# Row hats of two taps on ScalarE, row distances of seven taps on GpSimd, the silu table behind y's copy, one more wait on GpSimd

## The chip, the cores and the metric

The kernel runs on all 8 cores of one Trainium2 chip. Each core has its own engines: TensorE (PE in the rows), VectorE (DVE), ScalarE (ACT), GpSimd (POOL) and the DMA queues of SyncE (SP) and ScalarE. Every core computes one of the 8 images and shares nothing with the others. The metric is the device time in microseconds of the slowest core, as the median of several runs.

## What is computed

A block of two layers on x of shape (8, 64, 16, 16): a deformable convolution with attention over nine taps, then a mixture of 16 experts of which a gate picks two per token. Cut to what matters:

```python
off  = conv2d(ln_c(x), w_off, b_off).reshape(B, G, KK, 2, H, W)      # G = 8 groups, KK = 9 taps
attn = softmax(conv2d(ln_c(x), w_attn, b_attn).reshape(B, G, KK, H, W), axis=2)
py, px = base_y + off[:, :, :, 0], base_x + off[:, :, :, 1]
samp = bilinear_sample(ln_c(x) by groups, py, px)
x = x + einsum('bgnkhw,bgkhw,ognk->bohw', samp, attn, wt) + b_out
t = tokens(x)                                    # (8, 256, 64)
y = ln_t(t)
dispatch = top-2 of softmax(y @ gate_w + gate_b), normalised
hidden = silu(y @ w1[e]) * (y @ w2[e])           # 16 experts, hidden width 128
out = t + sum_e dispatch[e] * (hidden @ w3[e])
```

## The kernel before

A core holds its 256 tokens as two tiles (j = 0 and 1) of 128 tokens on the partitions. The 9 taps of both tiles make 18 units, two of them a group (9 groups, n). Bilinear sampling is done as matmuls. The weight of image row r for a sample is the hat max(0, 1 - |row - r|), that of column c the hat of its column distance. Rows are looked at in windows of 4, so a sample has 4 row weights and 16 column weights.

**Row steps** (`rows`, VectorE, by chunk: "a" is taps 0 and 1 of tile 0, "b" its other seven taps, "c" all nine of tile 1): `beyond` (which window), `count`, `trow` (row inside the window), `drow` (distance to the 4 rows). For "a" VectorE goes on itself with `arow` and `hrow`, which make the negated hat. For "b" and "c" ScalarE does it with Abs and Relu (`row_weights` of the ScalarE block, L796 and L798). VectorE's own `row_weights` (L521) then multiplies with the softmax share. The semaphore `s_rows[c]` counts the steps.

**Softmax steps** (`soft`): `amax`, `ash` (VectorE), `exponentials` (ScalarE), `asum`, `arec`, `ashare` (VectorE).

**Column steps**: the distances come from VectorE for the first taps (`first_columns`) and from GpSimd for the rest (`col_distances`, L362). ScalarE does Abs (`abs_columns`, L850) and Relu (`hat_columns`, L858). `copy_centres` on ScalarE copies tile 1's column positions for GpSimd.

**Groups**: `build` (L287) multiplies row and column weights, on VectorE for groups 0 and 1 and on GpSimd for 2 to 8. TensorE transposes the result (`transposes`, L1000; `split_transposes`, L1013 from group 4 on), ScalarE copies it out of PSUM (`evacuate` by unit, L823; `evacuate_group`, L816), TensorE multiplies it with the image windows (`window_products`, L1032). Then `first_window` (L806 on ScalarE from group 4 on) and `pick` (L588, VectorE) choose the window's result.

**Tail**: `tail_transposes`, `tail`, `tail_conv` make the convolution's output, `residual_norm` the second norm, `y_transpose` and `y_first` (L839, ScalarE) the tokens by channel, `gate_logits` (L1077) and `route` the top two. The experts run in nine steps q: `hidden` (L1095, TensorE), `gate_hidden` (L919, Silu on ScalarE), `hidden` on VectorE (L697, the product), `expert_out` (L1110, TensorE), and `scale_experts` or `add_experts` (VectorE) with `add_scaled` and `sum_total` (GpSimd), which sum over the experts. Steps 0 to 3 are tile 0, steps 4 to 8 tile 1. `merge_base` (L735) takes GpSimd's sum of tile 1 into VectorE's last partial sums.

Each engine runs its instructions strictly in the order in which its block of the program writes them; that order is written out by hand and the semaphores hold an instruction, and all behind it on its engine, until its inputs are there. ScalarE's function table is changed once, from the one with Abs, Relu, Exp and Copy to the one with Silu; `silu_warm` is a Silu of one column that brings the load forward.

Of the kernel before, what the change touches and what calls it, by code (L numbers as in the profile page):

```python
# [19 lines left out]
ALU = mybir.AluOpType  # L20
# [4 lines left out]
P = 128  # L25
B, C, H, W = 8, 64, 16, 16
G, CG, KK = 8, 8, 9
# [33 lines left out]

CHUNKS = {"a": (0, 0, 2 * G), "b": (0, 2 * G, SAMPLES), "c": (1, 0, SAMPLES)}
# [35 lines left out]
def block_kernel(nc, x_tokens, w_pos, w_xl, positions, small, w_out, gate, gate_bias, w1, w2, w3, out):  # L98
    with ExitStack() as ctx:
# [44 lines left out]
        wcount = sb("wcount", [P, TILES, SAMPLES])  # L144
        hrow = sb("hrow", [P, TILES, SAMPLES, ROWS])
# [183 lines left out]
        def _(pool):  # L329
# [60 lines left out]

            pool.wait_ge(s_cst, 16)
            col_distances(0, 1)
            col_distances(0, 2)
# [11 lines left out]
            def add_scaled(q):  # L405

                j = EXPERT_STEPS[q][0]
                pool.wait_ge(s_acc, expert_reads(q + 1))
                pool.wait_ge(s_total, {1: 0, 2: 2, 3: 3, 5: 5}[q])
                nc.gpsimd.tensor_tensor(total[:, j], total[:, j], scaled[q % 2][:], ALU.add).then_inc(s_total, 1)  # L410
# [32 lines left out]
        def _(dve):  # L443
# [31 lines left out]
            def rows(c, step):  # L475
# [14 lines left out]
                if step == "trow":  # L490
                    dve.wait_ge(done, ROWS_OF["count"])
                    nc.vector.scalar_tensor_tensor(trow, wcount[:, j, lo:hi], -float(STEP), pos, ALU.mult,
# [6 lines left out]
                if step == "arow":  # L499
                    dve.wait_ge(done, ROWS_OF["drow"])  # L500
                    nc.vector.scalar_tensor_tensor(hrow[:, j, lo:hi], hrow[:, j, lo:hi], -1.0, hrow[:, j, lo:hi],
                                                   ALU.mult, ALU.max).then_inc(done, 1)
                if step == "hrow":
                    dve.wait_ge(done, ROWS_OF["arow"])
                    nc.vector.tensor_scalar(hrow[:, j, lo:hi], hrow[:, j, lo:hi], 1.0, 1.0, ALU.min,
                                            ALU.subtract).then_inc(done, 1)

            def row_weights(piece):
# [9 lines left out]
                else:  # L518
# [3 lines left out]
                    row_factors(first, last), hrow[:, j, lo:hi], -1.0 if c == "a" else 1.0,  # L522
# [131 lines left out]
            for step in ("beyond", "count", "trow", "drow", "arow", "hrow"):  # L654
                rows("a", step)
            first_columns()
            soft(0, "amax")
            soft(0, "ash")
            for step in ("beyond", "count", "trow", "drow"):
                rows("b", step)  # L660
# [8 lines left out]
            soft(1, "amax")  # L669
            soft(1, "ash")  # L670
# [535 lines left out]
```

## Time and profile before

| | |
|---|---|
| median of 3 runs | 57.2 us (57.05 to 57.65) |
| the profiled execution | 57.02 us, its slowest core's span 54.9 us |
| spans of the eight cores | 54.5 to 54.9 us |
| granted clock of TensorE, by core | 0.984 to 0.995 of full speed |
| busy share of the span: TensorE / its weight loads | 87% / 74% |
| VectorE / ScalarE / GpSimd | 75% / 53% / 52% |
| GpSimd's idle time ahead of add_residual(1) and add_scaled(5) | 0.89 and 0.55 us |
| the chain that ended last | TensorE 62%, VectorE 14%, ScalarE 13%, issue 5% |

The span runs from the first to the last instruction of a core; 2.1 us of the 57.02 lie outside it. Busy shares are means over stages with different limits. The chain follows the work that ended last back to what released it, step by step, so a stretch of it names the engine whose speed or order counted there.

### The profile page before, as it was taken

To read this page: it belongs to the slowest core of one execution; us is meant where nothing else is said; L and a number is where in the kernel's file an instruction comes from. 1 tells how busy PE (TensorE), PEld (TensorE's weight loads), DVE (VectorE), ACT (ScalarE), POOL (GpSimd) and SP (SyncE) were. 2 spreads that over 40 slices of the span, in tenths; PEclk is the share of its full clock that TensorE was granted. 3 is DMA by queue.
4 is the path that set the end of the run, shared out by engine and by line. 5 is a ranking of instruction groups with operands and counts; after the bars stand their busy time and mean duration, and the time that the engine had idled before them with its cause. 6 is when DMAs were issued, how large, how long until landed. Compare 5 with 4: busy or idle time off the path is not lost.

```text
span 54.9 us, 2128 instructions; the slowest of 8 cores (54.5 to 54.9 us)
## 1 busy us (share of the span) xinstructions
PE 47.8 (87%) x848; PEld 40.8 (74%) x848; DVE 41.1 (75%) x148; ACT 29.1 (53%) x64; POOL 28.4 (52%) x43
## 2 busy tenths in 40 slices
PE   2999799979797999999999997799999999699500
PEld 1677599946776989898989985796988988578300
DVE  3854659998999689784671858969977999996860
ACT  0350402889999999945878389159043144212200
POOL 4339000929999799999990030030032674628200
PEclk9999999999999999999999999999999999999995
DMA  0593176999910000000000000000000000010001
GB/s 0 100 154 147 67 96 191 221 224 215 322 19 7 12 0 0 0 12 0 0 0 18 0 0 0 0 12 0 0 0 6 12 0 0 0 24 0 0 0 24
DMA packets 1553, 2.58 MB, mean 47 GB/s; under 512 B 772, under 2 KB 1160, under 8 KB 1416
## 3 DMA queue, kind: packets, MB, share of 16 engines
q1 hardware_dynamic: 1248, 2.07, 15.8%
q10 hardware_dynamic: 296, 0.39, 4.6%
q8 instruction: 6, 0.10, 0.8%
q14 instruction: 3, 0.02, 0.2%
HBM read 2.39 MB, written 0.07 MB: 45 GB/s over the span
## 4 chain that ended last, share of the span: by engine, by line
PE 62%; DVE 14%; ACT 13%; issue 5%; DVEq 0%
PE banks L1032 19%; PE banks L1095 12%; PE banks L935 8%; PE banks L1013 6%; PE banks L1000 5%; PE banks L1110 5%; ACT silu L919 3%; PE banks L1065 3%; ACT L910 2%; ACT wgt_t L823 2%; PE banks L962 2%; DVE partial L728 2%; DVE hid L697 1%; PE banks L1077 1%; DVE hrow L497 1%
## 5 line engine op out<-in xcount | busy, mean ns | idle before, releaser
L287 POOL TENSOR_TENSOR wgt<-wrow,hcol 128x1024 f32<-128x1024 f32 x7 | 13.3, 1931 | 0.4 <-DVE wrow L521 0.4
L588 DVE COPY_PREDICATED samp<-beyond,banks 128x128 f32<-128x128 uint32 x36 | 10.8, 303 | 3.6 <-ACT samp L806 2.6
L1032 PE MATMUL banks<-win,wgt_t 128*64 128x80 f32 x288 | 11.9, 236 | 0.3 <-ACT wgt_t L823 0.3
L1032 PEld LDWEIGHTS banks<-win,wgt_t 128*64 128x64 f32 x288 | 10.6, 137 | 1.4 <-issue 0.7
L919 ACT ACTIVATE silu<-banks 128x512 f32<-128x512 f32 (+1 forms) x9 | 5.0, 550 | 10.7 <-PE banks L1095 10.7
L1095 PE MATMUL banks<-y_ch,w12s 64*128 64x128 f32 x128 | 9.4, 284 | 0.0
L1095 PEld LDWEIGHTS banks<-y_ch,w12s 64*128 64x128 f32 x128 | 7.9, 187 | 0.4
L935 PE MATMUL banks<-warm 128*128 128x256 bf16 x30 | 6.1, 372 | 1.1 <-DVE warm L444 1.1
L362 POOL TENSOR_TENSOR hcol<-px,cst 128x384 f32<-128x384 f32 (+1 forms) x5 | 4.3, 882 | 4.9 <-DVE px L560 3.9
L697 DVE TENSOR_TENSOR hid<-silu,banks 128x512 f32<-128x512 f32 (+1 forms) x9 | 5.6, 625 | 1.6 <-ACT silu L919 1.5
L1110 PE MATMUL banks<-w3s,hid 128*64 128x64 f32 x128 | 5.7, 229 | 1.1 <-DVE hid L697 1.1
L816 ACT ACTIVATE wgt_t<-banks 128x512 f32<-128x512 f32 x10 | 5.4, 594 | 2.3 <-PE banks L1013 2.3
L1110 PEld LDWEIGHTS banks<-w3s,hid 128*64 128x64 f32 x128 | 4.5, 137 | 2.3 <-DVE hid L697 1.6
L935 PEld LDWEIGHTS banks<-warm 128*128 128x128 bf16 x30 | 3.8, 133 | 2.5 <-DVE warm L444 1.1
L1000 PE MATMUL banks<-ident,wgt 128*128 128x128 f32 x32 | 4.6, 281 | 0.7 <-DVE wgt L287 0.4
L383 POOL TENSOR_TENSOR rstd<-var_eps,minus_half 128x1 f32<-128x1 f32 x2 | 1.1, 550 | 6.9 <-DVE var_eps L608 6.9
L1000 PEld LDWEIGHTS banks<-ident,wgt 128*128 128x128 f32 x32 | 3.4, 140 | 1.6 <-DVE wgt L287 0.8
L410 POOL TENSOR_TENSOR total<-total,scaled 128x256 f32<-128x256 f32 x4 | 2.9, 727 | 3.1 <-DVE scaled L710 3.1
L850 ACT ACTIVATE hcol<-hcol 128x384 f32<-128x384 f32 (+2 forms) x6 | 3.1, 520 | 2.6 <-DVE hcol L558 2.6
L823 ACT ACTIVATE wgt_t<-banks 128x512 f32<-128x512 f32 x8 | 4.3, 588 | 0.1
L1013 PE MATMUL banks<-ident,wgt 64*128 64x64 f32 x80 | 3.6, 228 | 0.0
L1013 PEld LDWEIGHTS banks<-ident,wgt 64*128 64x128 f32 x80 | 3.0, 138 | 0.6 <-issue 0.2
(110 smaller groups left out, 69.7 us busy)
## 6 DMA issues: line engine op xcount, KB each, us to landing
w12s<-in_w SPq DMA_DIRECT2D x2, 512.0 KB, 6.3
w3s<-in_w SPq DMA_DIRECT2D x1, 512.0 KB, 8.6
wxl<-in_w_xl ACTq DMA_DIRECT2D x1, 360.0 KB, 4.7
wp<-in_w_pos SPq DMA_DIRECT2D x1, 180.0 KB, 2.6
wo<-in_w_out SPq DMA_DIRECT2D x1, 160.0 KB, 6.8
x_tok<-in_x SPq DMA_DIRECT2D x1, 64.0 KB, 1.9
out_tokens<-result SPq DMA_DIRECT2D x2, 32.0 KB, 1.5
cst<-in_small ACTq DMA_DIRECT2D x1, 20.0 KB, 2.1
```

What stands on the lines that cost most here:

```text
L287: return eng.tensor_tensor(wgt[n % WGT_BUFS][:, lo:hi], row_factors(units[0], units[-1] + 1).unsqueeze(3).broadcast_to(shape), hcol[:, s, ...
L588: nc.vector.copy_predicated(samp[:, 2 * n:2 * n + 2].rearrange("p u g c -> p (u g) c"), past[:, 2 * G * n:2 * G * (n + 1), v - 1].unsqueez ...
L697: nc.vector.tensor_tensor(hid[q % 2][:, 0:width], silu[q % 2][:, 0:width], banks[:, H2_BANK + q % 2, 0:width], ALU.mult).then_inc(s_hid, 1)
L816: nc.scalar.activation(wgt_t[:, first:first + 2, :, tokens], banks[:, TR_BANK + h, :] .rearrange("p (u a t) -> p u a t", u=2, a=PAIRS), AC ...
L823: nc.scalar.activation(wgt_t[:, u % EVAC_BUFS], banks[:, TR_BANK + u % 2, :] .rearrange("p (a t) -> p a t", a=PAIRS), ACT.Copy).then_inc(s ...
L919: nc.scalar.activation(silu[q % 2][:, 0:width], banks[:, H1_BANK + q % 2, 0:width], ACT.Silu).then_inc(s_silu, 1)
L935: nc.tensor.matmul(banks[:, MM_BANK, 0:2 * P], warm[:, 0:P], warm[:, 0:2 * P], start=True, stop=True)
L1000: last = nc.tensor.transpose(banks[:, TR_BANK + u % 2, P * a:P * (a + 1)], wgt[n % WGT_BUFS][:, g:g + 2].rearrange("p g r w -> p (g r w)") ...
L1013: last = nc.tensor.transpose(banks[:, TR_BANK + h, col:col + C], wgt[n % WGT_BUFS][tokens, g:g + 2] .rearrange("p g r w -> p (g r w)"), id ...
L1032: last = nc.tensor.matmul(slots[half, :, 0:CW], wgt_t[:, u % EVAC_BUFS, a, half], win[:, a], start=True, stop=True)
L1095: last = nc.tensor.matmul(banks[:, bank + q % 2, P * i:P * (i + 1)], w12[rows, first + i, :], y_ch[rows, j], start=True, stop=True)
L1110: last = nc.tensor.matmul(banks[half, EO_BANK + q % 2, C * i:C * (i + 1)], hid[q % 2][:, tokens], w3s[:, first + i, :], start=True, stop=True)
```

## The change

It has four parts. (1) The last two row steps of chunk "a", `arow` and `hrow`, go from VectorE to ScalarE, as the first thing that ScalarE's `row_weights` does. The sign with which VectorE multiplied that chunk goes with them. (2) The `drow` step of chunk "b" goes from VectorE to GpSimd (`row_distances`), between its first two column distances. `trow` of that chunk is written to SBUF (`trow_b`) where it was in PSUM. (3) The steps of the row chains and softmax chains on VectorE alternate, and ScalarE's list of hats, exponentials, copies and evacuations is reordered. (4) In the tail `silu_warm`, and with it the table load, moves from behind `first_window(7)` to behind `y_first(0)`, and GpSimd's `add_scaled(3)` waits for tile 1's `disp` too (the last step of `route`).

```diff
+POOL_CHUNK = "b"
...
+            def row_distances(c):
+
+                j, lo, hi = CHUNKS[c]
+                shape = [P, hi - lo, ROWS]
+                pool.wait_ge(s_rows[c], ROWS_OF["trow"])
+                nc.gpsimd.tensor_tensor(hrow[:, j, lo:hi], trow_b[:].unsqueeze(2).broadcast_to(shape),
+                                        row_no.unsqueeze(1).broadcast_to(shape), ALU.subtract).then_inc(s_rows[c], 1)
+
             pool.wait_ge(s_cst, 16)
             col_distances(0, 1)
+            row_distances(POOL_CHUNK)
             col_distances(0, 2)
...
                 pool.wait_ge(s_total, {1: 0, 2: 2, 3: 3, 5: 5}[q])
+                if q == 3:
+                    pool.wait_ge(s_route[1], ROUTE["disp"])
                 nc.gpsimd.tensor_tensor(total[:, j], total[:, j], scaled[q % 2][:], ALU.add).then_inc(s_total, 1)
...
+                    if c == POOL_CHUNK:
+                        trow = trow_b[:]
                     nc.vector.scalar_tensor_tensor(trow, wcount[:, j, lo:hi], -float(STEP), pos, ALU.mult,
...
-                    row_factors(first, last), hrow[:, j, lo:hi], -1.0 if c == "a" else 1.0,
+                    row_factors(first, last), hrow[:, j, lo:hi], 1.0,
...
+            row_weights("a")
             abs_columns(0, 0)
...
-                if n == 7:
-
-                    nc.scalar.activation(silu_warm[:], cst[:, 0:1], ACT.Silu)
                 if n == 8:
                     y_first(0)
+
+                    nc.scalar.activation(silu_warm[:], cst[:, 0:1], ACT.Silu)
```

What the reordering does is seen in the order of instructions. VectorE, from chunk a's `drow` to the first `row_weights`, before (L485 `beyond`, L489 `count`, L492 `trow`, L497 `drow`, L534 and L537 `amax` and `ash`):

```order
L497 TENSOR_TENSOR hrow<-banks,cst 128x64
L501 SCALAR_TENSOR_TENSOR hrow<-hrow 128x64
L505 TENSOR_SCALAR hrow<-hrow 128x64
L558 TENSOR_TENSOR hcol<-banks,cst 128x256
L560 COPY px<-banks 128x72
L534 TENSOR_REDUCE amax<-banks 128x8
L537 TENSOR_TENSOR ash<-banks,amax 128x72
L485 TENSOR_TENSOR beyond<-banks,cst 128x224
L489 TENSOR_REDUCE wcount<-beyond 128x56
L492 SCALAR_TENSOR_TENSOR banks<-wcount,banks 128x56
L497 TENSOR_TENSOR hrow<-banks,cst 128x224
L521 SCALAR_TENSOR_TENSOR banks<-hrow,banks 128x64
```

The same place of the changed kernel, where line numbers are some 10 higher:

```order
L512 TENSOR_TENSOR hrow<-banks,cst 128x64
L498 TENSOR_TENSOR beyond<-banks,cst 128x224
L564 TENSOR_TENSOR hcol<-banks,cst 128x256
L566 COPY px<-banks 128x72
L540 TENSOR_REDUCE amax<-banks 128x8
L502 TENSOR_REDUCE wcount<-beyond 128x56
L543 TENSOR_TENSOR ash<-banks,amax 128x72
L507 SCALAR_TENSOR_TENSOR trow_b<-wcount,banks 128x56
L527 SCALAR_TENSOR_TENSOR banks<-hrow,banks 128x64
```

Three instructions have left this stretch, and chunk b's `beyond` and `count` stand ahead of `ash`, where they stood behind it.

ScalarE, from chunk b's row hats to the evacuation of unit 3, before (L850 and L858 are column hats, L823 the evacuations, L789 the exponentials of tile 1; the first `L823 ... x2` is units 0 and 1):

```order
L796 ACTIVATE hrow<-hrow 128x224
L798 ACTIVATE hrow<-hrow 128x224
L873 ACTIVATE px<-banks 128x72
L850 ACTIVATE hcol<-hcol 128x512
L858 ACTIVATE hcol<-hcol 128x512
L823 ACTIVATE wgt_t<-banks 128x512 x2
L850 ACTIVATE hcol<-hcol 128x384
L858 ACTIVATE hcol<-hcol 128x384
L850 ACTIVATE hcol<-hcol 128x384
L789 ACTIVATE banks<-ash 128x72
L823 ACTIVATE wgt_t<-banks 128x512 x2
```

The same place of the changed kernel (the Abs of 512 and `copy_centres` stand ahead of it now, behind the window copies):

```order
L806 ACTIVATE hrow<-hrow 128x224
L808 ACTIVATE hrow<-hrow 128x224
L833 ACTIVATE wgt_t<-banks 128x512
L868 ACTIVATE hcol<-hcol 128x512
L833 ACTIVATE wgt_t<-banks 128x512
L860 ACTIVATE hcol<-hcol 128x384
L868 ACTIVATE hcol<-hcol 128x384
L833 ACTIVATE wgt_t<-banks 128x512
L799 ACTIVATE banks<-ash 128x72
L860 ACTIVATE hcol<-hcol 128x384
L833 ACTIVATE wgt_t<-banks 128x512
```

Unit 0's evacuation has moved ahead of the Relu of 512, and units 2 and 3, which were evacuated one behind the other, now have tile 1's exponentials and an Abs of 384 between them.

ScalarE from `evacuate_group(8)` to the first experts, before (L806 `first_window`, L839 `y_first`, L919 the experts' Silu):

```order
L816 ACTIVATE wgt_t<-banks 128x8x64 x2
L806 ACTIVATE samp<-banks 128x128
L910 ACT_TABLE_LOAD
L910 ACTIVATE silu_warm<-cst 128x1
L806 ACTIVATE samp<-banks 128x128
L839 ACTIVATE y_ch<-banks 128x128
L919 ACTIVATE silu<-banks 128x512 x2
```

The same place of the changed kernel:

```order
L826 ACTIVATE wgt_t<-banks 128x8x64 x2
L816 ACTIVATE samp<-banks 128x128 x2
L849 ACTIVATE y_ch<-banks 128x128
L922 ACT_TABLE_LOAD
L922 ACTIVATE silu_warm<-cst 128x1
L929 ACTIVATE silu<-banks 128x512 x2
```

The load and the one-column Silu have passed the last `first_window` and `y_first(0)` and stand right ahead of the first expert's Silu.

## Rows read from the trace of the kernel before

**Rows 1.** The chain that ended last: start us, us, engine, tensor, line, instructions.

```profile
13.93 1.33 PE banks L1032 x32
15.26 0.60 PE banks L1000 x4
...
17.74 1.26 PE banks L1032 x32
...
49.31 0.61 PE banks L1110 x16
...
51.38 0.23 DVE partial L735
```

**Rows 2.** ScalarE in order of time, 11 to 20 us: start, us, instruction.

```profile
11.05 0.39 ACT L796 ACTIVATE hrow<-hrow 128x224 f32<-128x224 f32 x1 [0.18 <-DVE hrow L497]
...
12.67 0.63 ACT L858 ACTIVATE hcol<-hcol 128x512 f32<-128x512 f32 x1
13.21 1.07 ACT L823 ACTIVATE wgt_t<-banks 128x512 f32<-128x512 f32 x2
...
15.15 0.51 ACT L850 ACTIVATE hcol<-hcol 128x384 f32<-128x384 f32 x1
...
15.88 1.09 ACT L823 ACTIVATE wgt_t<-banks 128x512 f32<-128x512 f32 x2
...
18.09 1.07 ACT L823 ACTIVATE wgt_t<-banks 128x512 f32<-128x512 f32 x2
```

**Rows 3.** VectorE in order of time, 9 to 15 us: start, us, instruction.

```profile
9.54 0.38 DVE L485 TENSOR_TENSOR beyond<-banks,cst 128x224 f32<-128x224 f32 x1
...
11.19 1.29 DVE L287 TENSOR_TENSOR wgt<-banks,hcol 128x512 f32<-128x512 f32 x2
...
13.67 1.23 DVE L287 TENSOR_TENSOR wgt<-banks,hcol 128x1024 f32<-128x1024 f32 x1
```

**Rows 4.** GpSimd: its second column distances and first_shares, in order of time.

```profile
10.38 0.84 POOL L362 TENSOR_TENSOR hcol<-px,cst 128x384 f32<-128x384 f32 x1
...
24.57 0.41 POOL L376 TENSOR_TENSOR samp<-samp,arec 128x128 f32<-128x128 f32 x1
```

**Rows 5.** ScalarE in order of time, 32 to 37 us.

```profile
32.60 1.28 ACT L910 ACT_TABLE_LOAD   x1
33.89 0.20 ACT L910 ACTIVATE silu_warm<-cst 128x1 f32<-128x1 f32 x1
...
34.16 0.27 ACT L839 ACTIVATE y_ch<-banks 128x128 f32<-128x128 f32 x1
35.91 0.60 ACT L919 ACTIVATE silu<-banks 128x512 f32<-128x512 f32 x1 [1.48 <-PE banks L1095]
```

**Rows 6.** VectorE in order of time: picks of groups 7 and 8, four each.

```profile
33.16 2.49 DVE L588 COPY_PREDICATED samp<-beyond,banks 128x128 f32<-128x128 uint32 x8
```

**Rows 7.** TensorE in order of time: y's transpose, tile 0.

```profile
33.53 0.33 PE L1071 MATMUL banks<-ident,y_tok 128*128 128x128 f32 x1
```

**Rows 8.** VectorE's route steps of tile 0 (37.88) and tile 1 (46.04), and hid(5).

```profile
37.88 0.16 DVE L643 TENSOR_TENSOR gp<-gexp,gp 128x1 f32<-128x1 f32 x1
...
38.48 0.18 DVE L651 TENSOR_TENSOR disp<-hotp 128x16 f32<-128x16 f32 x1
...
46.04 0.53 DVE L643 TENSOR_TENSOR gp<-gexp,gp 128x1 f32<-128x1 f32 x1
...
47.16 0.17 DVE L651 TENSOR_TENSOR disp<-hotp 128x16 f32<-128x16 f32 x1
47.25 0.68 DVE L697 TENSOR_TENSOR hid<-silu,banks 128x512 f32<-128x512 f32 x1
```

**Rows 9.** GpSimd's add_scaled(3) and the last sum of tile 1, in order of time.

```profile
45.83 0.72 POOL L410 TENSOR_TENSOR total<-total,scaled 128x256 f32<-128x256 f32 x1 [0.88 <-DVE scaled L710]
...
50.62 0.32 POOL L426 TENSOR_TENSOR base<-pair_sum 128x64 f32<-128x64 f32 x1
```

**Rows 10.** ScalarE's Silu of step 6, in order of time.

```profile
47.50 0.60 ACT L919 ACTIVATE silu<-banks 128x512 f32<-128x512 f32 x1 [1.11 <-PE banks L1095]
```

More of the change, by code:

```diff
@@ L144, in block_kernel @@
         wcount = sb("wcount", [P, TILES, SAMPLES])
+        trow_b = sb("trow_b", [P, SAMPLES - 2 * G])
         hrow = sb("hrow", [P, TILES, SAMPLES, ROWS])
@@ L498, in rows @@
                                             row_no.unsqueeze(1).broadcast_to(shape), ALU.subtract).then_inc(done, 1)
[L499 to L506, printed above, removed]
             def row_weights(piece):
@@ L653, in _ @@
             route_steps = list(ROUTE.value)
-            for step in ("beyond", "count", "trow", "drow", "arow", "hrow"):
+            for step in ("beyond", "count", "trow", "drow"):
                 rows("a", step)
+            rows("b", "beyond")
             first_columns()
             soft(0, "amax")
+            rows("b", "count")
             soft(0, "ash")
-            for step in ("beyond", "count", "trow", "drow"):
-                rows("b", step)
+            rows("b", "trow")
             row_weights(0)
@@ L669, in _ @@
             soft(1, "amax")
+            rows("c", "beyond")
             soft(1, "ash")
-            for step in ("beyond", "count", "trow", "drow"):
+            for step in ("count", "trow"):
                 rows("c", step)
-            for step in ("asum", "arec", "ashare"):
-                soft(1, step)
+            soft(1, "asum")
+            rows("c", "drow")
+            soft(1, "arec")
             first_window(0)
+            soft(1, "ashare")
             row_weights(3)
@@ L878, in _ @@
             copy_windows()
+            abs_columns(0, 1)
+            copy_centres()
             row_weights("b")
-            copy_centres()
-            abs_columns(0, 1)
+            evacuate(0)
             hat_columns(0, 1)
-            evacuate(0)
             evacuate(1)
@@ L886, in _ @@
             hat_columns(0, 2)
+            evacuate(2)
+            exponentials(1)
             abs_columns(1, 0)
-            exponentials(1)
-            evacuate(2)
             evacuate(3)
+            row_weights("c")
             hat_columns(1, 0)
-            row_weights("c")
             for n in range(1, GROUPS):
```

## The prediction

> **What bounds the kernel now.** I read the chain that ended last first, then each engine in order of time around its turns. The reader is to see three stretches. From 13.93 to 17.74 the chain alternates between TensorE and ScalarE: window(0) starts when ScalarE has evacuated unit 0, window(1) when it has evacuated unit 3 [rows 1, 2]. ScalarE has hardly a gap there: between 11.05 and 18.09 its pieces follow each other, and only the row hats at 11.05 waited, 0.18 us, for VectorE [rows 2]. From window(1) at 17.74 the chain stays on TensorE almost without idle time up to y. Then ScalarE holds it: the table load and the one-column Silu stand ahead of the last window copy and y's copy [rows 5]. Last, near 46, VectorE's route steps hold hid(5), for which TensorE waits [rows 8]. So the change touches three places that set the end, and each is worked out by itself. Times of the changed kernel below are estimates made from these rows.
>
> **The front, ScalarE's new order.** Two rules of joining are read off the rows: an instruction that needs nothing of the one ahead starts about 0.09 before its end, one that does need it about 0.03 after.
>
> VectorE: arow and hrow leave, chunk b's beyond and count (0.38 each, [rows 3]) go ahead of ash. The two pairs of steps nearly cancel, because alternating chains overlap where dependent steps left gaps; I take ash 0.05 later (bounds: 0.05 earlier to 0.3 later). What this buys is behind it: chunk b's drow (0.39) and the steps that row_weights(0) queued behind are out of the way, so the first build starts when the exponentials and the first column hats are done, near 10.30 against 11.19 [rows 3]. TensorE's first transposes then stand behind its own warming matmuls, not behind VectorE, and are through by the time ScalarE gets to evacuation 0.
>
> GpSimd: 224 elements of subtraction, not in the trace. The 384 elements of the column distances, 24 rows of 16, took 0.84 [rows 4]. By element the 224 would cost 0.49; by inner row, of which they have 56 of 4, 1.96. first_shares, 128 elements in 16 rows of 8, took 0.41 [rows 4]: by row it would have been 0.56, by element 0.28. A line through both by elements gives 0.57, which I take as the nearer. They stand from about 10.25 (the second distances began at 10.38 and now follow the first 0.15 earlier) to 10.8, and ScalarE wants them near 11.5, behind the Abs of 512 and the copy of centres: covered, with 0.7 us to spare. The distances behind them on GpSimd come half a microsecond later than they else would, but still before ScalarE's Abs of them, and group 2's build waits for the Relu of 512 anyway.
>
> ScalarE: the two new hats of 64 columns fall into the idle time ahead of the first column hats and cost nothing. The window copies ended at 10.87, where the idle 0.18 ahead of 11.05 begins [rows 2], and now near 10.92. Then, by the durations in the rows, Abs of 512 (0.62), copy of centres (0.23), two row hats (0.39 each), evacuation 0 (0.58, from 12.21), Relu of 512 (0.63, ends 13.31), evacuation 1 (0.58, ends 13.81), Abs and Relu of 384 (0.52 each) end at 14.77. Before, that same work ended at 15.24. TensorE's window(0) gets its second unit at 13.95 and ends near 14.60. VectorE's build(1) waits for the Relu at 13.31, lasts 1.23 [rows 3] and ends at 14.57. So transposes of unit 2 start near 14.63, against 15.26 [rows 1]: 0.63 us won.
>
> It is given back at the next step. Evacuation 2 now stands ahead of work that it need not wait for: ScalarE is through at 14.77 and idles until unit 2's transposes end, 15.25. Evacuation 2 runs 15.27 to 15.86, then the exponentials (0.21) and the Abs of 384 (0.51, [rows 2]), which were done ahead of it before, and evacuation 3 ends at 16.91. Before, two evacuations in a row ended at 16.97 [rows 2]. Window(1) came 0.77 us after that end, so it comes near 17.68, against 17.74. ScalarE reaches evacuation 4 at the same 18.05 to 18.09, so evacuations 4 to 7 are where they were, and TensorE, which runs without a gap from here, keeps only **0.05 us** (bounds: 0.15 lost to 0.6 won, the last if the exponentials and the Abs cost evacuation 3 nothing).
>
> **y's copy ahead of the table load.** The load and its Silu take ScalarE from 32.60 to about 34.00, then come first_window(8) and y's copy, 34.16 to 34.43 [rows 5]. y's transpose, behind the window matmuls of group 8, runs from 33.53 to 33.86 [rows 7]. Without the load in front, first_window(8) runs from about 33.64, y's copy from 33.90 to 34.17: 0.26 earlier. hidden(0) needs pick(7) as well, which ends about 34.40, half way through the eight picks [rows 6]; with y's copy at 34.17 the gate's matmuls are through at the same moment, so both limits meet and the 0.26 stands. The load is then hidden behind hidden(0): 34.19 plus 1.28 is 35.47, and 0.11 into silu_warm the next instruction may start [rows 5], at 35.59. The first experts' Silu, at 35.91 before, is wanted at 35.65. Cover left: 0.06 us. What follows to step 4 hangs on TensorE and ScalarE in turn and moves along. **0.26 us** won (bounds: 0.15 to 0.28).
>
> **GpSimd's new wait.** In tile 1 the step p1 (gp), a product of two SBUF columns, took 0.53 us, in tile 0 0.16 [rows 8]. In tile 1 it stands beside add_scaled(3), which runs from 45.83 to 46.55 [rows 9], and p1 ends at 46.57: it was held until GpSimd was through. The steps up to disp took 1.12 us from p1's start, in tile 0 0.60. With add_scaled(3) behind disp the difference of 0.52 goes, and hid(5) starts near 46.73 instead of 47.25, expert_out(5) at 47.46 right behind hidden(6). The full 0.52 doesn't reach the end: hid(6) waits for the Silu of step 6, which ends at 48.10 [rows 10] and hasn't moved. It starts at 48.13, expert_out(6) follows near 48.86 to 48.90 where it stood at 49.24 to 49.31 [rows 1], and from there all moves by about **0.40 us** (bounds: 0, if p1 is held by something else, to 0.5).
>
> Behind the new wait on GpSimd stand sum_total(0) with tile 0's store, add_residual(1), add_scaled(5) and sum_total(1), for which merge_base waits. add_scaled(3) comes near 46.9 instead of 45.83 [rows 9], 1.07 later, but GpSimd stood idle for 0.89 and 0.55 us ahead of the residual and of add_scaled(5), waiting for VectorE: 1.44, which takes it up. add_scaled(5) still waits for scaled(5) alone, which comes about 0.05 earlier, so the last sum ends near 50.9 (50.94 in [rows 9]), and merge_base, at 51.38 before [rows 1], wants it at 50.98. Cover left: 0.1 us. Tile 0's store goes out a microsecond later, still well ahead of the last one.
>
> **The sum.** 0.05 + 0.26 + 0.40 = 0.71 us off the profiled execution's 57.02 is 56.31. That execution lies 0.18 under the median of 57.2, at the lower end of the three runs; I put the median at 56.4.
>
> **The rivals.**
> (a) The front pays after all. If evacuation 3 isn't held by the work that now precedes it, window(1) comes 0.55 us earlier, and the builds on GpSimd, which also move up by about 0.45, let it through: 55.8. Against it: ScalarE's list is one queue, and evacuations 4 to 7 stand behind the same total of work.
> (b) GpSimd's wait frees nothing, since p1 was slow for another reason or the moved additions hold VectorE elsewhere: 57.02 - 0.31 = 56.7. Against it: p1's end follows add_scaled(3)'s end by 0.02.
> (c) The row distances cost GpSimd by inner row, 1.96 us. From 1.25 us on they hold ScalarE's row hats, and all behind them up to window(1): 0.7 us later, so 57.02 + 0.7 - 0.66, 57.05, no change.
> (d) Slower: the table load costs more than its own 1.28 us where an instruction waits right behind it. In its old place silu_warm followed at once, so the rows speak against this. With a second stretch of 1.28 the first experts' Silu would start at 36.85 instead of 35.91; it decides from 0.06 us on. 57.02 + 0.94 - 0.45 = 57.5.
>
> The Trainium skill, "ScalarE: Activation LUTs", What ACT_TABLE_LOAD costs, puts a switch at a load of 1283 ns and a drain of some 1380 ns, 2.66 us in all. The load in this trace agrees, 1.28 us; the drain isn't seen at this place, since silu_warm starts 0.01 us after the load [rows 5]. By that rule the sum would be (d)'s.
>
> **How the numbers follow.** The forecast, all three terms within their likely sizes, 56.1 to 56.7: 0.72. (a) 0.08, (b) 0.08, (c) 0.06, (d) 0.06. A measurement of this kernel can tell about 1% from no change, here 0.57 us. The forecast's gain is 0.7 with an uncertainty of about 0.2, so some four fifths of its 0.72 lie beyond 1%: 0.56, and with (a) 0.64 faster. (d) and a little of (c) make 0.06 slower, the rest, 0.30, is within 1%. The range of 8 in 10 takes the forecast with most of (a) and (b): 55.8 to 56.9.
>
> **What would show it.** In the changed kernel's profile: the first build near 10.30; transposes of unit 2 near 14.63; ScalarE idle for half a microsecond ahead of evacuation 2, and evacuation 3 ending near 16.9; window(1) within 0.15 of 17.68. The table load right behind y's copy, and no wait of the first Silu for it. p1 of tile 1 in about 0.16 us, and TensorE's wait ahead of expert_out(5) gone. The prediction is wrong if window(1) comes before 17.4 or after 17.9, if the first Silu starts after the load rather than after hidden(0), or if merge_base waits for GpSimd.

## The result, and the profile after

The change made the kernel slower: 57.64 us against 57.2, a ratio of 1.0075 with a 95% interval of 1.0055 to 1.0095. The forecast was 56.4. Medians are over all runs; the ratios leave out the runs with a die at a lower clock and those more than 1.5% above the fastest of their kernel.

"Work" below is the stretch on one core from the start of chunk a's `beyond` (VectorE, tile 0) to the end of the last `result`; the profile gives both. It differs by some 0.03 us between most cores of one kernel. The two profiled executions split like this:

| us | before | changed |
|---|---|---|
| first instruction of the work starts | 7.30 | 7.46 |
| work | 45.55 | 45.50 |
| last result to the end of the span | 2.08 | 2.64 |
| outside the span | 2.09 | 1.78 |
| profiled execution | 57.02 | 57.38 |

So of the 0.71 us forecast hardly 0.05 arrived in the work, and from the last result to the end of the run 0.25 was lost: 0.56 more inside the span, 0.31 less outside it. The chain that ended last, changed kernel, core 2 (start us, us, what):

```profile
13.81 1.24 DVE wgt L289
15.05 0.04 issue
15.10 0.67 PE banks L1010 x4
15.77 0.02 issue
15.79 0.60 ACT wgt_t L833
16.39 0.12 ACT banks L799
16.51 0.44 ACT hcol L860
16.95 0.50 ACT wgt_t L833
17.44 0.14 issue
17.58 0.63 PE banks L1010 x4
18.21 1.26 PE banks L1042 x32
...
34.63 0.51 DVE samp L594 x2
35.14 0.05 issue
35.19 2.07 PE banks L1105 x32
...
49.35 0.69 PE banks L1120 x16
...
51.48 0.23 DVE partial L745
```

This core began its work 0.16 us later than the one of [rows 1], so subtract 0.16. Window(1) then starts at 18.05 against 17.74 in [rows 1]: the front lost 0.31. Ahead of hidden(0) the chain now runs over VectorE's picks, not over ScalarE. `expert_out(6)`, the last line but one, starts at 49.19, against 49.24 to 49.31 before: by then the front's loss has been won back.

ScalarE in order of time, changed kernel, core 2, answering to [rows 2]:

```profile
10.45 0.62 ACT L877 ACTIVATE win<-banks 64x160 f32<-64x160 f32 x2
11.10 0.63 ACT L860 ACTIVATE hcol<-hcol 128x512 f32<-128x512 f32 x1
11.75 0.23 ACT L883 ACTIVATE px<-banks 128x72 f32<-128x72 f32 x1
11.88 0.38 ACT L806 ACTIVATE hrow<-hrow 128x224 f32<-128x224 f32 x1
12.29 0.39 ACT L808 ACTIVATE hrow<-hrow 128x224 f32<-128x224 f32 x1
12.59 0.58 ACT L833 ACTIVATE wgt_t<-banks 128x512 f32<-128x512 f32 x1
13.06 0.62 ACT L868 ACTIVATE hcol<-hcol 128x512 f32<-128x512 f32 x1
...
15.79 0.60 ACT L833 ACTIVATE wgt_t<-banks 128x512 f32<-128x512 f32 x1 [0.65 <-PE banks L1010]
16.28 0.23 ACT L799 ACTIVATE banks<-ash 128x72 f32<-128x72 f32 x1
16.43 0.51 ACT L860 ACTIVATE hcol<-hcol 128x384 f32<-128x384 f32 x1
16.85 0.59 ACT L833 ACTIVATE wgt_t<-banks 128x512 f32<-128x512 f32 x1
```

The idle time ahead of evacuation 2 and the two instructions between it and evacuation 3 are there as forecast. But the list reaches evacuation 0 at 12.43 (with the 0.16 off) instead of 12.21.

The end, changed kernel. What SyncE's queue waited for at the last store, first on core 1, then on core 2 (us in total, times, longest):

```profile
SPq L100 <- DMA out_tokens<-result: 1.1, 1, 1.1
```

```profile
SPq L100 <- DMA out_tokens<-result: 1.9, 1, 1.9
```

And the DMA engines from 50 to 56 us on core 1, in 40 slices of 0.15 us (bytes are put down to the slice in which a packet starts; 16 KB of instructions read 109 GB/s):

```profile
GB/s 128 27 0 0 0 0 109 0 0 0 0 0 0 0 0 0 0 0 0 0 0 0 0 0 5 145 67 2 0 0 0 0 0 0 0 0 0 0 0 0
...
q8 instruction: 1, 0.02, 1.3%
...
out_tokens<-result SPq DMA_DIRECT2D x1, 32.0 KB, 1.5
```

The same on core 2:

```profile
GB/s 161 58 0 0 0 0 0 0 0 0 0 0 0 0 0 0 0 0 0 0 109 0 0 0 0 58 144 3 12 2 0 0 0 0 0 0 0 0 0 0
...
q8 instruction: 1, 0.02, 1.0%
...
out_tokens<-result SPq DMA_DIRECT2D x1, 32.0 KB, 2.2
```

Queue 8 brings TensorE's instructions, 16 KB at a time: instructions added on TensorE alone move its packets, as the shifts below show. On core 1 the last of these packets starts in the slice at 50.9, two microseconds ahead of the last result (52.91). On core 2 it starts in the slice at 53.0, just after the result (52.96), when the store is being issued; it lasts 0.96 us, and the store lands 2.2 us after its issue instead of 1.5. In the twenty traces of this study, 160 cores, six have such a packet starting within 0.3 us behind the last result: those six need 2.5 to 2.9 us from the result to the end of the span, the other 154 need 1.86 to 2.08. What counts is where the packet ends. On the eleven cores where it ends 0.38 to 1.36 us behind the last result, the span ends 1.50 to 1.57 us after the packet; on all others it ends 1.86 to 1.91 us after the result. The slowest core of the kernel before is one of the eleven: its 2.08 holds 0.2 us of the same wait. Judged by their spans, at least 35% of the cores were late by more than 0.5 us in 19 runs of the changed kernel, and every run had one; of 216 cores of the kernel before none.

### The profile page after: what moved, and what is told of

It reads as the page before. It is cut to its first block, busy times and chain, and to the rows that moved or that the text cites. A ratio compares the mean times of both kernels' runs of the same rounds, so it can differ in the third digit from the quotient of the medians.

```text
span 55.6 us, 2128 instructions; the slowest of 8 cores (54.8 to 55.6 us)
## 1 busy us (share of the span) xinstructions
PE 48.3 (87%) x848; PEld 40.9 (74%) x848; DVE 39.5 (71%) x145; ACT 29.7 (53%) x66; POOL 28.9 (52%) x44
## 4 chain that ended last, share of the span: by engine, by line
PE 57%; DVE 17%; ACT 13%; issue 4%; POOL 1%; DVEq 0%
PE banks L1105 15%; PE banks L1042 14%; PE banks L945 8%; PE banks L1120 6%; PE banks L1023 5%; DVE samp L594 5%; PE banks L1010 4%; ACT silu L929 3%; ACT wgt_t L833 3%; DVE wgt L289 2%; ACT hcol L860 2%; ACT hcol L868 2%; PE banks L972 2%; DVE partial L738 1%; PE banks L1075 1%
```

## The experiments

**One part at a time.** Three kernels make one part each; the fourth tests a first theory of the late last store.

`front_alone`: the changed kernel without the moved `silu_warm` and without GpSimd's wait. `silu_alone`: the kernel before with `silu_warm` behind `y_first(0)`. `wait_alone`: the kernel before with the wait:

```diff
+                if q == 3:
+                    pool.wait_ge(s_route[1], ROUTE["disp"])
```

`store0_held`: the kernel before with tile 0's store held back:

```diff
                     sp.wait_ge(s_sum, 2)
+                    sp.wait_ge(s_acc, expert_reads(6))
```

> The kernel before with the new front alone (row hats of chunk a on ScalarE, row distances of chunk b on GpSimd, the interleaved chains and ScalarE's new list); the silu table and GpSimd's waits as before. From chunk a's beyond to the last result the kernel before takes 45.54 us and the changed one 45.48. Theory of the trace after: the front loses 0.3 us and all else in the body stays, so 45.85, with window(1) starting 10.68 us after beyond (10.37 before). Rival, the prediction's own step: the front is worth 0.05 us, 45.5. On the end: if the late first store makes the last one slow, none is slow here, its store being early; if it is an instruction fetch that meets the store, some cores may show a slow one.

> The kernel before with the silu table behind y's copy alone. Theory of the trace after: y's copy comes 0.26 us earlier, but hidden(0) starts a quarter of a microsecond behind the last pick of group 7, as before, so the body stays at 45.54 (within 0.05). Rival, the prediction's own step: hidden(0) follows the gate's matmuls and the body falls by 0.26 to 45.28.

> The kernel before with GpSimd's one wait more alone (add_scaled(3) behind disp of tile 1). Both the prediction and the trace after expect the body 0.36 to 0.40 shorter, 45.15, with p1 of tile 1 in 0.16 us. On the end: if the late first store makes the last one slow, some cores' last store takes 0.7 us longer here, and the total gains nothing or little; if it is an instruction fetch that meets the store, that depends on where the fetch falls.

> The kernel before with one wait more on the store queue: tile 0's store goes out when step 5's scaling is done, about 1.6 us later than it did, 3.7 us ahead of the last store instead of 5.3, as in the changed kernel. The body is untouched, 45.54. If a late first store makes the last one slow, several cores take 2.6 us from the last result to the end and the total is 0.3 to 0.7 us longer; if an instruction fetch meets the last store, nothing changes, 57.2.

Beside 57.09 of the kernel before:

| | median | ratio, 95% interval | work |
|---|---|---|---|
| front_alone | 57.64 | 1.0072 [1.0037, 1.0107] | 45.85 |
| silu_alone | 57.1 | 1.0005 [0.9969, 1.0042] | 45.54 |
| wait_alone | 57.29 | 1.0011 [0.997, 1.0051] | 45.17 |
| store0_held | 57.06 | 0.9998 [0.9985, 1.0011] | 45.54 |

The work of before is 45.54. So the front costs 0.31, the silu move nothing, the wait wins 0.37; together 45.48, which is what the changed kernel has. The times of two of them show something else: front_alone lost more than its 0.31 (in five of ten runs 2.4 to 2.5 us lie outside the span; its trace names no cause, but has no last TensorE packet on four cores), and wait_alone's 0.37 was lost to the last store, late, by their spans, on 11 of 80 cores and in eight of ten runs. A late store of tile 0 is not the cause: store0_held had no late last store.

**Why the front lost, and why the silu move won nothing.** `front_runs` is front_alone with evacuations 2 and 3 in a row:

```diff
-            evacuate(2)
-            exponentials(1)
             abs_columns(1, 0)
+            exponentials(1)
+            evacuate(2)
             evacuate(3)
```

`silu_pick` is silu_alone with one pick of group 7 ahead of y (`pick` now takes a list of its four steps; that part of the edit is left out here):

```diff
-            for step in ("x1", "stats", "moments", "eps", "y"):
+            for step in ("x1", "stats", "moments", "eps"):
                 residual_norm(0, step)
-            pick(7)
+            pick(7, (1,))
+            residual_norm(0, "y")
+            pick(7, (2, 3, 4))
```

> The front alone (row hats of two taps on ScalarE, row distances of seven on GpSimd, chains interleaved; the table load and GpSimd's sums as in the kernel before), but ScalarE's list has the column hats' Abs of group 1's second part and the second exponentials ahead of evacuations 2 and 3, which then stand in a row as in the kernel before. In the front alone the time from chunk a's first row instruction on VectorE to the last result was 45.86 us, against 45.54 in the kernel before. Theory A (ScalarE's split of the two evacuations costs the time, since evacuation 3 waits 0.6 us of its own behind the exponentials): evacuation 3 ends some 0.5 us earlier and that time falls to 45.3 to 45.5, the median by 0.4 to some 57.1 us or less. Rival B (ScalarE's total work up to window(1) is the limit, whatever its order): the exponentials and the Abs stand in front instead of behind, the hats of chunk c come no earlier, the time stays within 0.1 of 45.86 and the median near 57.6 us. Rival C (the ready-ahead exponentials make evacuation 2 late): over 46.0, some 57.8 us.

> The silu move alone, with one pick of group 7 put ahead of y on VectorE, so that the chain from y's transpose to y's copy starts one pick (some 0.26 us) later and the last pick of group 7 ends one y operation later but no later for what follows. With the silu move alone y's copy came 0.26 us earlier and hidden(0) of TensorE began no earlier (27.40 us after the first row instruction in both). Theory A (hidden(0) was held by the last pick of group 7, the residual norm of y stands in front of it): y needs its operands late enough that a pick fills a wait, so the four picks end up to 0.25 us earlier, hidden(0) begins up to 0.25 earlier, and the time from first row instruction to last result falls from 45.54 to 45.3. Rival B (VectorE does not wait ahead of y; the picks end when they did and y's copy is later by a pick): the time stays at 45.54 within 0.05, or rises by up to 0.1.

front_runs: work 45.39 (one core 45.69, unexplained), median 57.02, ratio 0.9993 [0.996, 1.0025]. ScalarE there, core 5 (its work starts 0.13 us after that of [rows 2]):

```profile
15.03 0.51 ACT L858 ACTIVATE hcol<-hcol 128x384 f32<-128x384 f32 x1
15.70 0.23 ACT L797 ACTIVATE banks<-ash 128x72 f32<-128x72 f32 x1 [0.16 <-DVE ash L541]
15.87 1.07 ACT L831 ACTIVATE wgt_t<-banks 128x512 f32<-128x512 f32 x2
```

The two evacuations are through at 16.94, in the changed kernel at 17.44 (its core began 0.03 later), and the front wins 0.15 where it had lost 0.31. Theory A holds: the split cost 0.46.

silu_pick: work 45.28, 0.26 less, as theory A said. VectorE waited for GpSimd's `rstd` ahead of y; a pick fits in there. In silu_alone y's copy had come 0.27 earlier (26.58 after the start of the work instead of 26.85), yet hidden(0) stood at 27.40 in both; here it is at 27.14. The chain in silu_pick, core 0, runs over ScalarE again:

```profile
33.76 0.28 ACT samp L808
34.04 0.27 ACT y_ch L841
34.30 0.04 issue
34.35 0.39 PE banks L1078 x2
34.74 1.32 PE banks L1096 x21
```

But the kernel's median is 58.04 (ratio 1.0177 [1.0139, 1.0215]): 3.1 to 3.6 us lie outside the span. Its DMA engines, core 0, 51 to 58 us in slices of 0.175 us:

```profile
GB/s 0 0 0 0 0 0 0 0 0 0 0 0 0 0 34 151 3 0 0 0 0 0 0 0 0 0 0 0 0 47 0 0 0 0 0 94 0 0 0 0
```

The last result is at 52.70. The 94 is TensorE's last 16 KB, 4.5 us behind it; the 47 is 8 KB on another instruction queue, 14, which the kernel before fetches there too. It is read here as VectorE's, since VectorE's is the only list that the change made shorter, and the changed kernel's trace has no such packet behind the end; no run tests that alone.

**What the last instruction fetch does.** Four kernels shift TensorE's instructions by 16 (the expectation's count is wrong: it is six warming matmuls and two more, eight, each with its weight load). `wait_pad`, `after_pad`, `pad_alone`, `silu_pick_pad` are the kernel of the name with this:

```diff
-WARM = (20, 2, 4, 4)
+WARM = (20, 4, 6, 6)
...
                 if n == 8:
                     y_transpose(0)
+                    for _ in range(2):
+                        nc.tensor.matmul(banks[:, TR_BANK + 1, 0:2 * P], warm[:, 0:P], warm[:, 0:2 * P], start=True, stop=True)
```

> GpSimd's new wait alone, with 14 more warming matmuls and two more behind the first y transpose, 16 TensorE instructions that stand in idle places and feed nothing. In the wait alone the time from first row instruction to last result was 45.17 us on every core, but on 12.5% of the cores of its runs a 16 KB instruction fetch began 0.1 to 0.2 us after the last result and the last store ended 0.7 us later; 7 of 9 runs had such a core, which set the time (57.14 to 57.41; without one 56.59 and 56.74). Theory A (the fetch follows the position in TensorE's instructions, so 16 more of them ahead of it put its trigger some 16 instructions earlier in the last stage, 1 to 2 us before the last result): no core shows a late last store, the time from first row instruction to last result stays 45.17, the median falls to 56.6 to 56.7 us. Rival B (the late store comes from something else, as GpSimd's sum or the store queues, which are left as they are): an eighth of the cores stay late, the median stays at 57.2 to 57.4.

> The changed kernel whole, with the same 16 TensorE instructions more in idle places. In the changed kernel 35% of the cores of its runs had the late last store, and each run had at least one. Theory A (TensorE's instruction fetch meets the last store): no core shows it, and the median falls by 0.6 to 0.7 from 57.64, to 56.9 to 57.05 us, a little under the kernel before (57.1 to 57.2), with 45.48 us from first row instruction to last result as without the additional instructions. Rival B (something else makes the store late): a third of the cores stay late, and the median stays at 57.5 to 57.7.

> Control: the kernel before with nothing but the 16 additional TensorE instructions in idle places. Theory A (they only move the last instruction fetch): the fetch starts some 2.6 us before the last result on every core instead of 0.7 to 0.9 or not at all, the time from first row instruction to last result stays 45.54, and the median stays within 0.2 of 57.05 us, since no store of the kernel before met the fetch. Rival B (the additional matmuls themselves make the kernel faster, by the clock or otherwise, and so account for part of the 0.6 and 0.74 us that they gave the wait alone and the changed kernel): 56.5 us or less, or a time from first row instruction to last result under 45.4.

> The silu move with one pick of group 7 ahead of y, plus the 16 additional TensorE instructions. Without them this kernel took 58.04 us although its time from first row instruction to last result fell to 45.28 and its largest span to 54.6: 3.1 to 3.6 us of the time lay outside the span, against 1.8 to 2.2 elsewhere, and its trace shows the last 16 KB instruction fetch of TensorE not before the end but 4.5 us after the last result on three cores, 2.6 us after the span's end. Theory A (that late fetch is the 1.1 to 1.4 us): with the trigger 16 instructions earlier the fetch falls before the result, the part outside the span is 1.9 to 2.2 again, and the median is 56.7 to 56.9 us. Rival B (something else of that kernel, its VectorE order for one, lengthens the end): 57.9 to 58.1 again.

`best` is wait, silu move, early pick and this shift on the kernel before; `best_front` has front_runs' front as well.

> The kernel before with GpSimd's new wait, the silu move, one pick of group 7 ahead of y, and the 16 additional TensorE instructions; the front as in the kernel before. By the runs of the parts: the wait 0.37 and the pick with the silu move 0.26 less from first row instruction to last result, so 45.54 - 0.63 = 44.91 if they add, and with no late store and 2.0 us outside the span some 56.35 to 56.5 us. Rival (the pick's gain is given back at GpSimd's sums, which now end last): 45.17, 56.7 us.

> The same as best, with the front of the changed kernel as well (row hats of two taps on ScalarE, row distances of seven on GpSimd), in which ScalarE's evacuations 2 and 3 stand in a row. In that order the front alone took 45.39 against 45.54. If the parts add: 44.91 - 0.15 = 44.76 us from first row instruction to last result, and without the VectorE instruction fetch behind the end (three VectorE instructions fewer; the part outside the span was 1.8 with no such fetch) 56.0 to 56.3 us. Rival (with the front the last fetch falls elsewhere and meets a store or comes behind the end): 56.6 us or more.

| | median | ratio, 95% interval | work | last fetch against the last result, by core |
|---|---|---|---|---|
| wait_pad | 56.69 | 0.9943 [0.9917, 0.9969] | 45.17 | -2.6 to -2.4, all |
| after_pad | 56.9 | 0.997 [0.9945, 0.9994] | 45.48 | -2.6 to -2.5, one -0.75 |
| pad_alone | 57.84 | 1.0149 [1.0118, 1.0181] | 45.55 | +4.1 on two, -2.5 on one, none seen on five |
| silu_pick_pad | 57.66 | 1.0108 [1.0082, 1.0135] | 45.27 | +3.9 to +4.2 on six, none seen on two |
| best | 57.68 | 1.0114 [1.0083, 1.0145] | 44.90 | +4.5 on three, -2.6 to -0.9 on three, none seen on two |
| best_front | 57.42 | 0.999 [0.995, 1.003] | 44.73 | +0.1 and +0.2 on two, +4.1 on one, -2.6 to -2.3 on three, none seen on two |

The work adds up in every one of them. The two kernels that had late stores lost them, which is theory A. The control and silu_pick_pad fit neither of their theories: in pad_alone the shift itself put the fetch behind the end and the kernel lost 0.75 us, and in silu_pick_pad the fetch stayed there, 3.9 to 4.2 us behind the result. best missed its 56.35 to 56.5 with the fetch behind the end too, and best_front came out as its rival had it: a late store on two cores of its trace, and 3.0 to 3.3 us outside the span in seven of its eleven runs. In all five kernels whose trace shows a fetch 3.9 to 4.5 us behind the result, 2.5 to 3.2 us of the profiled execution lie outside the span; in the other fifteen it is 1.8 to 2.1, but for front_alone's 2.5. The kernel before is not free of it: in 6 of its 112 executions beside these kernels 2.8 to 3.1 us lie outside a span of the usual length, but none of them was profiled. So a fetch near the end costs in two ways, and 16 instructions don't say where it goes.

**A shift by half a fetch and by a quarter.** 120 instructions more at TensorE's start, of the same 5,120 columns:

```diff
-WARM = (20, 2, 4, 4)
+WARM = (80, 2, 4, 4)
...
-            keep_warm(WARM[0])
+            for _ in range(WARM[0]):
+                nc.tensor.matmul(banks[0:32, MM_BANK, 0:64], warm[:, 0:32], warm[:, 0:64], start=True, stop=True)
```

The kernels with 60 have 50 matmuls of 102 columns and weights of 64.

> The changed kernel with 120 TensorE instructions more ahead of all its work: the 20 warming matmuls of 256 columns at its start become 80 of 64 columns, the same 5,120 columns. Theory A (the last 16 KB instruction fetch comes at a place in TensorE's instructions, some 20 ahead of the last in the changed kernel, and one such fetch holds 256): the fetches come 120 instructions earlier in the work, the last some 5 to 6 us ahead of the last result on every core, no core has a late last store, the time from first row instruction to last result stays 45.48, and the median is 56.8 to 57.0 us. Rival B (its place is set by something else, as the 16 instructions of the first padding, which gave no such shift in the kernel before, suggest): it stays within 1 us of the last result on some cores, and the median is 57.4 or more.

> Control: the kernel before with the same 120 instructions. With 16 it took 57.84 us, 0.75 more, with its 45.54 us from first row instruction to last result unchanged, and 2.5 to 3.2 us outside the span instead of 2.1. Theory A: the last fetch 5 to 6 us ahead of the result on every core, nothing behind the end but VectorE's fetch, 2.1 us outside the span, 57.0 to 57.2 us. Rival B: fetches behind the end again, 57.6 or more.

> GpSimd's new wait alone with the same 120 instructions. Theory A: 45.17 us from first row instruction to last result, no late store, 56.6 to 56.8 us. Rival B: late stores on some cores, or fetches behind the end, 57.2 or more.

> All that shortened the time from first row instruction to last result (the front with evacuations 2 and 3 in a row, the silu move with one pick ahead of y, GpSimd's wait) with the 120 instructions in place of the 16; with 16 that time was 44.73 and the median 57.42, because on some cores the last fetch met the last store and in some runs lay behind the end. Theory A: 44.73 us as before, the last fetch 5 to 6 us ahead of the result, 1.8 us outside the span, 56.0 to 56.2 us, faster than the kernel before by 1.5% or more. Rival B: 57 us or more.

> The changed kernel with 60 TensorE instructions more ahead of all its work (50 warming matmuls of 102 columns for 20 of 256). With 120 the last instruction fetch came 5.2 to 5.9 us ahead of the last result on all cores and no store was late, but core 4 lost 0.61 us near its window(0), where TensorE stood 0.88 us without a releaser after the 212th matmul, while a 16 KB instruction fetch that had begun at 12.23 us was only just through. Theory A (both are places in TensorE's instructions): with 60 the 212th matmul falls into the wait for evacuation 3, where 0.6 us are idle anyway, and the last fetch comes some 3 to 4.5 us ahead of the result; no late store, no wait without a releaser, 45.48 us from first row instruction to last result on every core, and 56.8 to 57.0 us. Rival B (fetches are late at times wherever they fall): some cores lose 0.3 us or more again, 57.2 us.

> All that shortened the work, with 60 instructions in place of 120. Theory A: 44.73 us from first row instruction to last result on every core (with 120 one core had 44.99), the last fetch 3 to 4.5 us ahead of the result, 1.8 us outside the span, 56.0 to 56.15 us. Rival B: 56.2 us or more, cores of unequal work again.

| | median | ratio, 95% interval | work, core by core | last fetch |
|---|---|---|---|---|
| after_pad120 | 57.2 | 0.9999 [0.9965, 1.0033] | 45.5, one 46.09 | -5.9 to -5.2 |
| before_pad120 | 57.31 | 1.0048 [1.0014, 1.0082] | 45.54 to 45.59 | -6.2 to -5.7 |
| wait_pad120 | 56.93 | 0.9967 [0.9944, 0.999] | 45.18, two 45.48 and 46.05 | -5.8 to -5.0 |
| best_front120 | 56.2 | 0.9849 [0.9821, 0.9876] | 44.73, one 44.99 | -5.2 to -4.8 |
| after_pad60 | 56.85 | 0.9964 [0.9948, 0.9979] | 45.47 to 45.54 | -3.9 to -3.2 |
| best_front60 | 56.32 | 0.9901 [0.9868, 0.9935] | 44.73 to 44.81 | -3.6 to -3.5 |

With either shift the last fetch lies ahead of the result on all 48 cores and no store is late: it follows the place in TensorE's instructions. At 120 another fetch hurts: single cores lose 0.3 to 0.9 us of work (in before_pad120's trace only 0.05; its other runs have spans up to 55.7, so likely the same). That puts three of the four medians at 120 between the times of their two theories. TensorE in order of time in after_pad120, core 4:

```profile
13.48 0.53 PE L1043 MATMUL banks<-win,wgt_t 128*64 128x80 f32 x9 [0.26 <-ACT wgt_t L833]
14.89 1.05 PE L1043 MATMUL banks<-win,wgt_t 128*64 128x80 f32 x23 [0.88 <-issue]
```

Window(0) stands still for 0.88 us after nine of its 32 matmuls, and no engine released it. A 16 KB packet of queue 8 had started at 12.23, while the inputs still filled the DMA engines (busy share 1.00 from 12 to 13 us), and taken 1.30 us. The other cores bear out that its lateness is what counts: in the four traces at 120 the four cores that lose 0.26 us or more are those on which this packet starts latest, 4.1 to 5.0 us after the start of the work, against 0.6 to 4.0 on the other 28, and on three of the four TensorE stands still ahead of the same matmul. With 60 the place moves to where TensorE idles anyway, and the work is the same on all cores again, as theory A had it. after_pad60 lands on its 56.85. best_front60 misses its 56.0 to 56.15: its work is right, but in two of six runs 2.3 to 2.5 us lie outside the span, unexplained.

best_front120 is faster than both kernels: 1.5% under the kernel before, in four runs.

## Why the prediction was wrong, step by step

- **VectorE's front, GpSimd's row distances: right.** The first build starts at 10.53 here, 10.37 with the 0.16 off, against 10.30. The subtraction of 224 elements took 0.56 (0.57 by the line through both rows of [rows 4]), and nobody waits for it; rival (c) falls.
- **ScalarE's front: a wrong joining rule, and with it the sign.** The prediction let every instruction that needs nothing of the one ahead start 0.09 before its end. The Abs of 512 behind the window copies starts 0.03 after their end (11.07 to 11.10), the copy of centres 0.02 after the Abs (11.73 to 11.75): 0.23 us more over the two. That is the 0.22 by which evacuation 0 is late. Build(1) then follows the Relu by 0.13 instead of 0.03. From there the working holds, ScalarE's half microsecond of idle time and the give-back at evacuations 2 and 3 included, but shifted: "0.05" won became 0.31 lost, outside its own bounds, and window(1) at 18.05 lies past the 17.9 that the prediction had named as a sign of being wrong. The kernel before already had a seam against the rule: its copy of centres, which needs nothing of the row hats ahead, starts 0.03 after their end.

```profile
11.47 0.39 ACT L798 ACTIVATE hrow<-hrow 128x224 f32<-128x224 f32 x1
11.89 0.23 ACT L873 ACTIVATE px<-banks 128x72 f32<-128x72 f32 x1
```

  front_runs shows that the list's order, not its total, set this, so the argument against rival (a) ("one queue, the same total of work") fell too.
- **y's copy: the failing step is "both limits meet and the 0.26 stands".** The copy did come 0.27 earlier (silu_alone). But hidden(0) doesn't follow pick(7) at once, a delay that the prediction put at nothing. On core 2 the fourth and last pick of group 7 ends at 34.93:

```profile
34.63 0.30 DVE L594 COPY_PREDICATED samp<-beyond,banks 128x128 f32<-128x128 uint32 x1
```

  The matmuls start at 35.19, 0.26 later. In between the trace has two wait instructions of TensorE, from 34.97 and from 35.08, and the first weight load at 35.16. (The chain's "x2" above takes in the first pick of group 8, for which hidden(0) does not wait.) In the kernel before both limits had met already, at 27.40 after the start of the work. silu_pick moved the pick and got the 0.26; there both waits are passed while the gate's matmuls run.
- **The table load: right.** 1.28 us as in [rows 5], `silu_warm` 0.01 after it, and the first Silu waits 0.24 for hidden(0), not for the load:

```profile
34.35 0.28 ACT L849 ACTIVATE y_ch<-banks 128x128 f32<-128x128 f32 x1
34.65 1.28 ACT L922 ACT_TABLE_LOAD   x1
35.94 0.20 ACT L922 ACTIVATE silu_warm<-cst 128x1 f32<-128x1 f32 x1
36.39 0.60 ACT L929 ACTIVATE silu<-banks 128x512 f32<-128x512 f32 x1 [0.24 <-PE banks L1105]
```

- **GpSimd's wait: right, 0.37 for 0.40.** VectorE's p1 and what follows, answering to [rows 8], core 2:

```profile
46.52 0.16 DVE L649 TENSOR_TENSOR gp<-gexp,gp 128x1 f32<-128x1 f32 x1
46.59 0.49 DVE L653 TENSOR_SCALAR hotp<-cst,top_nof,gp 128x16 f32<-128x16 f32 x2
47.12 0.18 DVE L657 TENSOR_TENSOR disp<-hotp 128x16 f32<-128x16 f32 x1
47.21 0.68 DVE L707 TENSOR_TENSOR hid<-silu,banks 128x512 f32<-128x512 f32 x1
```

  and GpSimd, answering to [rows 9]:

```profile
47.46 0.73 POOL L423 TENSOR_TENSOR total<-total,scaled 128x256 f32<-128x256 f32 x1 [2.04 <-DVE disp L657]
...
51.05 0.32 POOL L439 TENSOR_TENSOR base<-pair_sum 128x64 f32<-128x64 f32 x1
```

  p1 takes 0.16 instead of 0.53 (rival (b) falls), and the last sum ends at 51.37, 0.11 ahead of merge_base: the cover forecast as 0.1. The Trainium skill, "SBUF — State Buffer", section SBUF: two separate sides, says that GpSimd and a VectorE instruction with two SBUF inputs lock each other out for a whole instruction; 0.53 beside add_scaled(3) and 0.16 without it agree.
- **The end: no step had it.** The prediction took the path from the last result to the end of the run as fixed. The late store added some 0.7 us on a core of every run, while the 8 KB packet behind the end is gone and the part outside the span is 0.31 less. after_pad60, the changed kernel without the meeting, is 0.20 under the kernel before of its own runs (56.85 against 57.05), where the changed kernel was 0.44 above: 0.64 apart.

The miss of 1.24 us is thus 0.36 in the front, 0.26 at y's copy and 0.03 at the wait; the other 0.59 lies outside the work, and the 0.64 that after_pad60 wins back shows that the meeting at the end is of that size. Rival (d)'s time, 57.5, is near the result for another reason.

What stays open: why the last fetch starts anywhere from 2.6 us before to 4.5 us behind the result when its place lies near TensorE's last instructions, why GpSimd's wait alone brings it to the store, and what lengthens the end in two runs of best_front60.

## What to carry to other kernels

Before putting a released resource on the sum, look at both limits of the next start, with the delay from the end of each to that start taken from a row, not as zero. Compare the work and the end of the run separately: a kernel whose work is 0.8 us shorter can be slower, if an instruction fetch falls on its last store or behind its end. When a small change moves the time without moving the work, shift one engine's instructions by a known number and look again.

## What the runs showed of the hardware

- TensorE's instructions come in 16 KB packets, seven in this kernel, one about every 250 recorded instructions. The Trainium skill, "Runtime: NRT & Kernel Launch", section Instruction fetch mechanics, has blocks of 16 KiB, 256 instructions, of which the next is fetched while the current one runs, at a cost mostly hidden; the spacing agrees. Not hidden were 0.88 us in window(0) of after_pad120, 0.6 to 1.0 us of a store that meets such a packet, and what lies outside the span when one comes behind the end.
- ScalarE's neighbours overlap by some 0.09 us only at some seams: not from the window copies to an Abs (+0.03), nor from an Abs or a Relu in SBUF to a copy out of PSUM (+0.02 and, in the kernel before, +0.03).
